# An adapter kernel with reordered head queues: down 0 split around tile 1's transposition, W_up's later slots in one transfer each

**Trace summary.** One profiled execution on the slowest core, in us unless ns is written; L12 is line 12 of the kernel. 1 busy time (PEld: TensorE's weight loads), 2 busy tenths in 40 slices (PEclk: granted clock), 3 DMA queues, 4 the chain that ended last, 5 costly groups with the idle time before them and its releaser, 6 DMA issues.

```text
span 135.9 us, 4056 instructions
## 1 busy us (share of the span) xinstructions
PE 126.1 (93%) x846; PEld 112.7 (83%) x847; DVE 113.3 (83%) x276; ACT 84.9 (62%) x179; POOL 104.6 (77%) x118
## 2 busy tenths in 40 slices
PE   6995989999999999999999999999999999999830
PEld 6884967999999997999999999999999999998610
DVE  1797699889879997888888898888788978897992
ACT  0766686647665778667666666666666666666600
POOL 7001984568989998889888888888888889889960
PEclk9999999999999999999999999999999999999995
DMA  1968777996554564455545445455556633331366
GB/s 35 341 205 269 236 239 257 263 253 188 164 180 140 151 171 127 144 157 150 161 150 154 154 157 154 154 154 154 154 154 161 148 77 80 77 77 42 82 166 178
DMA packets 13249, 21.95 MB, mean 161 GB/s; under 512 B 2345, under 2 KB 3890, under 8 KB 13234
## 3 DMA queue, kind: packets, MB, share of 16 engines
q1 hardware_dynamic: 8850, 15.74, 40.3%
q10 hardware_dynamic: 4384, 6.05, 15.5%
HBM read 13.39 MB, written 8.65 MB: 162 GB/s over the span
## 4 chain that ended last, share of the span: by engine, by line
PE 55%; POOL 11%; SPq 10%; DMA 7%; issue 6%; DVE 4%; POOLq 3%; ACT 2%; ACTq 1%; DVEq 0%
PE hg_ps L887 21%; PE y_ps L921 21%; POOL res L402 8%; DMA lnb_rows<-in_L_cond_ln_b_dram 7%; PE xT_ps L873 6%; SPq L249 5%; PE xT_ps L832 3%; PE hg_ps L896 3%; POOL xb L385 2%; POOLq L215 2%; SPq L255 2%; DVE res L748 1%; SPq L281 1%; ACT normed L499 1%; POOL rstd L391 1%
## 5 line engine op out<-in xcount | busy, mean ns | idle before, releaser
L385 POOL TENSOR_TENSOR xb<-x_sb,bu_rows 128x512 f32<-128x512 f32 x33 | 42.8, 1299 | 10.1 <-DVE bu_rows L687 9.8
L402 POOL TENSOR_TENSOR res<-normed,lnb_rows 128x512 f32<-128x512 f32 x31 | 39.7, 1282 | 8.7 <-ACT normed L499 8.1
L479 ACT ACTIVATE g<-hb 128x256 f32<-128x256 f32 x33 | 13.8, 419 | 35.4 <-DVE hb L700 35.4
L712 DVE BATCH_NORM_STATS2 r_stats<-y_ps 128x6 f32<-128x512 f32 x33 | 22.9, 694 | 5.8 <-issue 5.8
L921 PE MATMUL y_ps<-wu_hi,gT_hi 128*128 (+1 forms) x66 | 23.3, 433 | 1.2 <-ACT gT_hi L484 1.2
L692 DVE TENSOR_TENSOR xT_lo<-xT_ps,xT_hi 128x512 fp32r<-128x512 f32 x33 | 22.7, 687 | 1.7 <-ACT xT_hi L474 1.7
L887 PE MATMUL hg_ps<-wd_hi,xT_hi 128*128 x132 | 23.9, 303 | 0.0
L733 DVE SCALAR_TENSOR_TENSOR scaled<-y_ps,r_mv,lnw_rows 128x512 f32<-128x512 f32 x31 | 23.0, 744 | 0.4 <-issue 0.2
L391 POOL TENSOR_TENSOR rstd<-var_eps,half_neg 128x1 f32<-128x1 f32 x33 | 18.1, 549 | 6.3 <-DVE var_eps L721 5.9
L499 ACT ACTIVATE normed<-scaled,rstd 128x512 f32<-128x512 f32 x31 | 22.3, 722 | 0.0
L873 PE MATMUL xT_ps<-ident,x_sb 128*128 128x128 f32 x132 | 19.7, 273 | 1.6 <-DMA x_sb<-in_x_dram 1.6
(11 more groups left out here) (88 smaller groups left out, 150.1 us busy)
## 6 DMA issues: line engine op xcount, KB each, us to landing
x_sb<-in_x_dram SPq DMA_DIRECT2D x64, 128.0 KB, 2.8
out_dram<-res ACTq DMA_DIRECT2D x33, 128.0 KB, 2.4
out_dram<-res SPq DMA_DIRECT2D x33, 128.0 KB, 2.4
wd<-in_L_cond_W_down_dram ACTq DMA_DIRECT2D x3, 512.0 KB, 4.9
wu<-in_L_cond_W_up_dram SPq DMA_DIRECT2D x6, 256.0 KB, 3.7
lnw_rows<-in_L_cond_ln_w_dram SPq DMA_DIRECT2D x1, 768.0 KB, 8.3
lnb_rows<-in_L_cond_ln_b_dram SPq DMA_DIRECT2D x1, 768.0 KB, 9.9
x_sb<-in_x_dram ACTq DMA_DIRECT2D x2, 128.0 KB, 3.3
```

Of the source, the lines that this page charges most:

```text
L385: pool.tensor_tensor(xb[:, c % DEEP, :], x_sb[:, c % FAR, :], bu_rows[:, ds(e * H, H)], ALU.add).then_inc(xb_ready, 1)
L402: pool.tensor_tensor(res[:, c % FAR, :], normed[:, c % DEEP, :], lnb_rows[:, ds(e * H, H)], ALU.add).then_inc(res_ready, 1)
L712: dve.bn_stats(r_stats[:, c % DEEP, :], y_ps[c % YBANKS][:]).then_inc(stats_ready, 1)
```

**Old kernel.**

- median of 3 runs: 137.83 us (137.77 to 138.47)
- the profiled execution's own time: 137.71 us
- its span: 135.9 us
- TensorE busy: 126.1 us (93%)
- VectorE busy: 113.3 us (83%)
- GpSimd busy: 104.6 us (77%)
- ScalarE busy: 84.9 us (62%)
- mean granted TensorE clock: 0.988

**Reference program.**

```python
Wd, bd = W_down[stream], b_down[stream]      # 512 x 256
Wu, bu = W_up[stream], b_up[stream]          # 256 x 512
h = jnp.einsum('bsh,bhk->bsk', hidden_states, Wd) + bd[:, None, :]
h = jax.nn.gelu(h, approximate=False)
h = jnp.einsum('bsk,bkh->bsh', h, Wu) + bu[:, None, :]
h = hidden_states + h
mean = jnp.mean(h, axis=-1, keepdims=True)
var = jnp.mean(jnp.square(h - mean), axis=-1, keepdims=True)
h = (h - mean) * jax.lax.rsqrt(var + 1e-05)
return h * ln_w[stream][:, None, :] + ln_b[stream][:, None, :]
```

**Modification.**

- TensorE: down 0 makes its two products with xT_hi before tile 1 is transposed and the one with xT_lo after it; down 2 comes before transpose_g 1; up 1 uses gT_lo before wu_lo, as up 0 and up 2 do.
- SyncE: slots 1 and 2 of W_up come in one transfer of 512 KB each where there were two of 256 KB; tile 5's rows are issued before ln_w, where they were behind it. Two of the last stores change places.
- ScalarE: W_up's casts (wu_high) are single halves, placed apart; keep_down_bias 1 stands before x_hi 1; x_hi 4 before gelu 3. Around tile 10 (LATE) g_hi 10 comes before the rescaling of tile 7, the rescaling of tile 6 before gelu 10, and tile 11 is written out, so that the loop begins a tile later. The register loads with the places of the last stores (place) are taken in the last tiles' bodies, where they stood behind the loop.
- VectorE: down_bias 0 stands before x_lo 1, down_bias 1 behind the second low half of slot 0, down_bias 2 and g_lo 1 before the second low half of slot 1.

```diff
--- before.py
+++ after.py
@@ -250,6 +250,10 @@
 
         def load_w_up(eng, slot, e):
 
+            if slot > 0:
+                both = w_up[ds(e, 1), :, :].rearrange("a (c p) n -> p (a c) n", p=P)
+                eng.dma_start(wu[:, slot, :, :], both).then_inc(wu_in[slot * KB], 16)
+                return
             for k in range(KB):
                 part = w_up[ds(e, 1), k * P:(k + 1) * P, :].rearrange("a p n -> p (a n)")
                 eng.dma_start(wu[:, slot, k, :], part).then_inc(wu_in[slot * KB + k], 16)
@@ -323,9 +327,9 @@
             load(3, 3, rows(head_regs[:2]))
             load(4, 4, entries(4, 0, 2))
             load_w_up(sp, 2, slot_expert(2, head_regs[2]))
+            load(5, 5, entries(5, 0, 2))
             sp.dma_start(lnw_rows[:], rows_of(ln_w, P)).then_inc(lnw_in, 16)
-            for t in range(5, 7):
-                load(t, t, entries(t, 0, 2))
+            load(6, 6, entries(6, 0, 2))
             sp.dma_start(lnb_rows[:], rows_of(ln_b, P)).then_inc(lnb_in, 16)
             for t in range(7, STORE_A_LAG):
                 load(t, t, entries(t, 0, 2))
@@ -342,7 +346,7 @@
             sp.reg_load(last_regs, slot_store[0:1, SLOTS - 2 * EARLY:SLOTS - 1])
             for t in range(TILES - STORE_A_LAG, TILES - EARLY):
                 store(t, t, *entries(t + STORE_A_LAG, 2, 1))
-            for i in range(EARLY):
+            for i in (1, 0, 2):
                 t = TILES - EARLY + i
                 store(t, t, sp.snap(last_regs[2 * i], min_val=0, max_val=B - 1))
             for i in range(FAR):
@@ -499,11 +503,10 @@
                 act.activation(normed[:, c % DEEP, :], scaled[:, c % DEEP, :], ACT.Copy,
                                scale=rstd[:, c % DEEP:c % DEEP + 1]).then_inc(normed_ready, 1)
 
-            def wu_high(slot):
-                for k in range(KB):
-                    act.wait_ge(wu_in[slot * KB + k], 16)
-                    act.copy(wu_hi[:, (slot * KB + k) * H:(slot * KB + k + 1) * H], wu[:, slot, k, :]).then_inc(
-                        wu_hi_ready, 1)
+            def wu_high(slot, k):
+                act.wait_ge(wu_in[slot * KB + (k if slot == 0 else 0)], 16)
+                act.copy(wu_hi[:, (slot * KB + k) * H:(slot * KB + k + 1) * H], wu[:, slot, k, :]).then_inc(
+                    wu_hi_ready, 1)
 
             def wd_high(e):
                 act.wait_ge(wd_in[e], 16)
@@ -535,24 +538,26 @@
                 keep_up_bias(e)
             x_hi(0, 0)
             keep_down_bias(0)
+            keep_down_bias(1)
             x_hi(1, 1)
-            keep_down_bias(1)
+            wu_high(0, 0)
             gelu(0, 0)
-            wu_high(0)
+            wu_high(0, 1)
             g_hi(0, 0)
             x_hi(2, 2)
+            seed(1, 1)
+            wu_high(1, 0)
             gelu(1, 1)
-            seed(1, 1)
-            wu_high(1)
+            wu_high(1, 1)
             g_hi(1, 1)
             x_hi(3, 3)
             gelu(2, 2)
-            wu_high(2)
+            wu_high(2, 0)
             g_hi(2, 2)
+            wu_high(2, 1)
             seed(2, 2)
-
+            x_hi(4, 4)
             gelu(3, 3)
-            x_hi(4, 4)
             seed(3, 3)
 
             for t in range(4, LATE + 1):
@@ -561,14 +566,25 @@
                 g_hi(t - 1, t - 1)
                 if t >= STORE_B_LAG:
                     store(t - STORE_B_LAG, t - STORE_B_LAG)
+                if t == LATE:
+                    rescale(t - 4, t - 4)
                 gelu(t, t)
                 if t <= 6:
                     x_hi(t + 1, t + 1)
                 if t >= 6:
                     x_hi(t + 2, t + 2)
                 seed(t, t)
-                rescale(t - 4, t - 4)
+                if t < LATE:
+                    rescale(t - 4, t - 4)
+            g_hi(LATE, LATE)
             rescale(LATE - 3, LATE - 3)
+            seed(LATE + 1, LATE + 1)
+            store(LATE + 1 - STORE_B_LAG, LATE + 1 - STORE_B_LAG)
+            gelu(LATE + 1, LATE + 1)
+            x_hi(LATE + 3, LATE + 3)
+            rescale(LATE - 2, LATE - 2)
+
+            last_places = {}
 
             def body(t, c):
 
@@ -578,10 +594,12 @@
                 gelu(t, c)
                 x_hi(t + 2, c + 2)
                 rescale(t - 3, c - 3)
-
-            tiles(act, body, LATE + 1, TILES - 3)
-
-            last_places = [place(t) for t in range(TILES - EARLY, TILES)]
+                if isinstance(t, int):
+                    for n in (t + 1, t + 2) if t == TILES - EARLY - 2 else (t + 2,):
+                        last_places[n] = place(n)
+
+            tiles(act, body, LATE + 2, TILES - 3)
+
             last = TILES - 1
             g_hi(last - 2, last - 2)
             seed(last - 1, last - 1)
@@ -597,9 +615,8 @@
             rescale(last - 2, last - 2)
             store(last - 5, last - 5)
             store(last - 4, last - 4)
-            store(last - 3, last - 3)
-            for t, batch in zip(range(TILES - EARLY, TILES), last_places):
-                store(t, t, batch)
+            for t in (last - 3, last - 1, last - 2, last):
+                store(t, t, last_places[t])
 
         @block.vector
         def _(dve):
@@ -750,20 +767,20 @@
                                          op0=ALU.mult, op1=ALU.add).then_inc(last_ready, 1)
 
             x_lo(0, 0)
-            x_lo(1, 1)
             dve.wait_ge(bd_ready, len(bd_banks))
             down_bias(0, 0, first_experts[0])
+            x_lo(1, 1)
             dve.wait_ge(xb_ready, 1)
             dve.tensor_copy(y_ps[0][:], xb[:, 0, :]).then_inc(seeded_first, 1)
             w_up_low(dve, 0, 0).then_inc(wu_lo_ready, 1)
-            down_bias(1, 1, first_experts[1])
             g_lo(0, 0)
             w_up_low(dve, 0, 1).then_inc(wu_lo_ready, 1)
+            down_bias(1, 1, first_experts[1])
             x_lo(2, 2)
             w_up_low(dve, 1, 0).then_inc(wu_lo_ready, 1)
-            w_up_low(dve, 1, 1).then_inc(wu_lo_ready, 1)
             down_bias(2, 2, first_experts[2])
             g_lo(1, 1)
+            w_up_low(dve, 1, 1).then_inc(wu_lo_ready, 1)
             x_lo(3, 3)
             stats(0, 0)
             w_up_low(dve, 2, 1).then_inc(wu_lo_ready, 1)
@@ -873,12 +890,14 @@
                     mm = pe.transpose(xT_ps[c % PAR][:, k * P:(k + 1) * P], x_sb[:, c % FAR, k * P:(k + 1) * P], ident[:])
                 mm.then_inc(xT_ready, 1)
 
-            def down(t, c, e):
+            def down(t, c, e, halves=(xT_hi, xT_lo)):
 
                 w0 = e * (KH * BN)
                 pe.wait_ge(xhi_ready, t + 1)
                 h = h_ps[c % PAR]
                 for x_half, w_half in ((xT_hi, wd_hi), (xT_hi, wd_lo), (xT_lo, wd_hi)):
+                    if x_half not in halves:
+                        continue
                     if isinstance(t, int) and t == 0 and w_half is wd_lo:
                         pe.wait_ge(wd_lo_ready, E)
                     if x_half is xT_lo:
@@ -887,7 +906,8 @@
                         mm = pe.matmul(h, x_half[:, c % PAR, k * P:(k + 1) * P], w_half[:, ds(w0 + k * BN, BN)],
                                        start=(w_half is wd_hi and x_half is xT_hi and k == 0),
                                        stop=(x_half is xT_lo and k == KH - 1))
-                mm.then_inc(h_ready, 1)
+                if xT_lo in halves:
+                    mm.then_inc(h_ready, 1)
 
             def transpose_g(t, c):
 
@@ -907,7 +927,7 @@
                 else:
                     pe.wait_ge(seeded, t)
                 parts = ((gT_hi, wu_hi), (gT_hi, wu_lo), (gT_lo, wu_hi))
-                if isinstance(t, int) and t in (0, E - 1):
+                if isinstance(t, int) and t < E:
                     parts = ((gT_hi, wu_hi), (gT_lo, wu_hi), (gT_hi, wu_lo))
                 for n, (g_half, w_half) in enumerate(parts):
                     if w_half is wu_lo and isinstance(t, int) and t < E - 1:
@@ -929,9 +949,10 @@
             e_next, e_up, e_down = [pe.snap(reg, min_val=0, max_val=E - 1) for reg in next_regs]
             warm_up(WARM_UPS[2], xT_ps[1])
             transpose_x(0, 0)
+            pe.wait_ge(wd_hi_ready, E)
+            down(0, 0, e_first, (xT_hi,))
             transpose_x(1, 1)
-            pe.wait_ge(wd_hi_ready, E)
-            down(0, 0, e_first)
+            down(0, 0, e_first, (xT_lo,))
             pe.wait_ge(bd_ready, len(bd_banks))
             down(1, 1, e_next)
             transpose_g(0, 0)
@@ -947,8 +968,8 @@
                     transpose_x(t + 3, c + 3)
                 up(t, c, e_up)
 
+            down(2, 2, e_down)
             transpose_g(1, 1)
-            down(2, 2, e_down)
             transpose_x(3, 3)
             up(1, 1, e_up)
 
```

**Predicted.** TensorE, busy 93% of the span, was taken to set the pace after the start, with VectorE limiting the start's gain. 0.9 us from the start plus 0.4 from tile 10 made 1.3: 137.83 to 136.5 us, between 135.8 and 137.5.

**Effect.** Change in run time: -0.46%.

The changed kernel takes 137.13 us (median of 20 runs, 136.82 to 137.77), the kernel before 137.87 us (median of 20 runs, 137.55 to 138.47). The median is 0.74 us lower. The ratio of the two kernels' runs is 0.9954, with a 95% interval of 0.9942 to 0.9966, so by it the gain is 0.46%, or 0.63 us (0.47 to 0.80). Forecast was 1.3 us. The profiled execution took 137.17 us with a span of 135.4 us, 0.5 us less than the span before. All times in rows are from single executions; the medians above are the measure.

What follows compares the result with a forecast made beforehand.

Steps and rivals of the forecast that it cites:

- 0.9 us of it from the start: Start of the kernel: earlier down 0 products and a shorter wait before up 0 were to save 0.9 us.
- 0.4 us from tile 10: ScalarE at tile 10: taking g_hi ahead of the second of two rescalings (1.33 us) was to save 0.4 us.
- ScalarE's wait of 0.38 us that was to go: Before up 0: the 0.38 us wait for gT_hi mostly goes, with gelu 0 ahead of W_up's second half cast.
- Filling TensorE's idle time with two products of down 0: TensorE's 1.62 us idle at the start takes 1.04 us of products; down 1's wait for its cast leaves about 0.6.
- the limit of the head: VectorE at the start: its queue idles only 0.39 and 0.30 us, so more than 1 us can't follow.
- The rival: GpSimd's backlog after ln_b at 32.4 us holds TensorE from tile 10: 137.8 us, perhaps 138.6; same 0.14, slower 0.06.
- The merged transfers: W_up's transfers at the start: same bytes, cast well after the landing, so counted as nothing.

Runs made afterwards that it cites:

- the new head alone: Changed kernel with ScalarE's order from tile 4 on and the last stores as in the kernel before: 137.82 us, ratio 1.0011.

**Why the prediction was wrong.**

**What was forecast and what came.** The forecast was 1.3 us less, 0.9 us of it from the start and 0.4 us from tile 10; measured were 0.74 us less, ratio 0.9954 (0.9942 to 0.9966). The direction was right. The size forecast was nearly double the difference of the medians, and just over double the 0.63 us that the ratio gives.

**The main cause of the measured gain is ScalarE's order around tile 10.** Before, the rescalings of tiles 6 and 7 (1.33 us) and the copy that seeds tile 11 (0.58 us) stood ahead of the cast of gT_hi for tile 10, so that TensorE, which paces the kernel, waited. Up 9 and up 10 stood 4.01 us apart; with the cast ahead they stand 3.48 us apart, the pace of the loop. With this order alone, put into the kernel before, the time fell from 137.84 to 136.71 us (ratio 0.9931, 0.9906 to 0.9956), and up 10 started at 53.46 us where it was 53.93. With all of the change but this order it stayed (137.82 us, ratio 1.0011, 0.9986 to 1.0037) and the wait came back. This step of the prediction held in its mechanism, though it named the rescalings alone: it had 0.4 us, and the traces show up 10 0.44 to 0.47 us earlier. By the time this order alone is worth more, 1.13 us by the medians and 0.6 us at least by the interval, which the traces do not explain. The gain at tile 10 did reach the end: up 32 of the changed kernel is 0.44 us earlier as well.

**The step that failed: 0.9 us from the start. It was worth nothing that the runs show** (with the new head alone 137.82 us against 137.84). Here down 0, up 0 and so on are the down and the up product of tile 0. By the traces of the changed kernel and the one before TensorE was 0.30 us ahead at up 0, 0.02 at up 1 and 0.16 behind at up 2. The 0.30 us at up 0 are the smaller part of the term, ScalarE's wait of 0.38 us that was to go: the cast of gT_hi came at 16.66 us for 16.96, no longer behind two casts of W_up. The larger part and what came behind were wrong in three things:

- *Filling TensorE's idle time with two products of down 0 was priced at 0.6 us; down 1 started 0.06 us earlier (14.70 for 14.76 us).* The idle time of 1.62 us could not all be used: the cast of tile 0 began at 11.32 us and the first product at 12.16. The rows before showed that already: the cast ended at 11.85 us, which leaves 0.99 us until 12.84 for products of 1.04 us. And the filling pushed tile 1's transposition from 12.84 to 13.23 us, onto the path: from there over ScalarE's cast to down 1 it is 1.47 us, which before had run beneath down 0. And down 1's third product starts at 15.76 us, where it was 15.71, because xT_lo of tile 1 is now made behind down 0's bias in VectorE's queue. With down 0 in one piece again the time was the same (137.08 us). With tile 1's transposition between the first two products down 1 started 0.31 us earlier, and its third product still at 15.76, with up 0 at 17.18.
- *What the prediction left out: down 2 now stands ahead of transpose_g 1.* The transposition of g, its cast and up 1 form a chain of 0.93 us. Before, down 2 lay over it; now only tile 3's transposition does, and the 0.3 us won at up 0 are spent there. The diff has this swap in two lines, and it was not priced at all. From up 0 to up 1 it was 4.12 us, 0.28 more than before. From up 1 to up 2 another 0.18 us went: up 1's last product starts at 22.24 us, just behind VectorE's subtraction for W_up's second slot (21.43 to 22.11), which now stands behind tile 2's bias and g_lo 1; with both low halves of that slot made early it was 3.85 us instead of 4.00. The gelu of tile 1, moved behind the cast of W_up, would not have allowed the old order without a wait either: it ran from 18.62 us on, where it ran from 17.70. With tile 1's gelu early and the transposition back in front, the cast was ready at 19.8 us and up 2 started 0.30 us earlier in the profiled execution, 0.09 us of which were there before the first product; the median of the time (137.28 us) did not show it. So the swap is what the trace of the changed kernel shows as the place of the loss, and a cure for it was not shown.
- *VectorE was named as the limit of the head.* With its two subtractions for W_up's first slot left out, 1.9 us of work, up 1 came 0.27 us closer to up 0 than in the changed kernel and 0.12 us closer than in another trace of the same head, and up 2 came no closer to up 1. It limits single products (g_lo, xT_lo, W_up's low half), not the head as a whole.

**The rival did not come about.** The strongest way to another side was that ln_b lands at 32.4 us and GpSimd's backlog eats the gain. ln_b was issued at 22.3 us and took 7.0 us to land, where it took 9.9; GpSimd's first shift started at 32.1 us, where it was 32.6. But with ScalarE's order alone ln_b landed at 32.0 us and the wait at tile 10 was gone, and with the new head alone it landed at 30.6 us and the wait was there, so ln_b's landing did not cause that wait. It stood in the chain of waits of before, with 10 us, and this misled: in that trace GpSimd waits at 37.1 and 41.0 us for VectorE, which is slack it had before tile 10 came.

**The merged transfers** were counted as nothing, which agrees with the head's zero; they were not tried alone.

**What stays open.** With ScalarE's order alone the median is 0.4 us lower than with the whole change. The intervals overlap. The traces have up 2 0.11 us earlier with ScalarE's order alone, but up 10 only 0.03 us (53.46 for 53.49), so TensorE's queue does not show a cost of the new head. The time from the last result to the end of the span varies between single executions (1.8 to 2.3 us with the last stores in the new order; 2.3 and 2.0 us in two kernels with the old one), which shows no effect of the order of the stores. Whether the new head costs something is not settled.

**What to carry to other kernels.**

Work that fills the idle time of the pacing engine delays whatever stands behind it; before counting the idle time as gain, add up the chain transposition, cast, product of the thing that is pushed back, since it lay beneath other work before. In a long diff of queue orders price each swap by what then no longer covers a hand-over between engines, also a swap of two lines in the middle. And look first for an engine off the path that does long, unhurried operations ahead of the one short cast that the pacing engine needs: the order around that cast carried the whole gain here.

**What the runs showed of the hardware.**

GpSimd and VectorE hold each other up. VectorE's subtraction for W_up, both operands in SBUF, took 1.23 us where it started while GpSimd was adding (at 16.06 us in the changed kernel; the additions ran from 12.97 to 16.74), and 0.68 us where it was put behind that work. In six traces this subtraction started 0.20 to 0.68 us before the end of the addition, took 0.76 to 1.23 us, and ended 0.54 to 0.56 us behind the addition's end every time. The other way round, a small operation of GpSimd (slot_same, 1x66) took 0.82 us where it started during VectorE's next such subtraction (at 17.72 us in the changed kernel), and 0.46 us in the kernel before, where it started ahead of it (at 17.75, the subtraction at 17.91). The line of the kernel with tile 1's gelu early, from VectorE's timeline:

```profile
16.80 0.68 DVE L270 TENSOR_TENSOR wu_lo<-wu,wu_hi 128x512 fp32r<-128x512 f32 x1
```

A memset of 0.95 us on GpSimd (128x1024 fp32 zeros, put into the kernel without the two subtractions), begun at 3.10 us, did the same to a VectorE operation of 0.19 us, which then took 0.71 us and ended at 4.09, just behind the memset's end at 4.05. The Trainium skill, page "SBUF — State Buffer", section "Who interferes with whom", says that a VectorE instruction with two SBUF inputs contends with a GpSimd instruction that reads SBUF, and that the port pair the two engines share is an exclusive lock. The subtractions that end a fixed time behind the addition agree with it.

A hand-over to TensorE costs more than the cast's duration: from the start of a 0.58 us cast on ScalarE to the start of the product that needs it were 0.84 us (11.32 to 12.16) and 0.83 us (13.87 to 14.70).
